# The end of a graph attention stage: where a normalised row is scaled, weighed and added

## The chip, the cores and the metric

One core of a Trainium2 chip runs the whole program, two layers of a graph network, as one launch. The metric is the device time of an execution in microseconds (us), from its first to its last instruction and what lies around them; less is better. The engines are TensorE (PE), VectorE (DVE), ScalarE (ACT), GpSimd (POOL) and SyncE (SP), whose queue issues most DMAs.

## The reference, cut to what matters

The second layer adds to each node's row x (3125 nodes, 256 features) the result of an attention over 50000 edges and that of a linear attention with two norms. Of `reference()` this much bears on the change:

```python
def rmsnorm(x, w):
    ms = jnp.mean(x * x, axis=-1, keepdims=True)
    return w * (x * jax.lax.rsqrt(ms + EPS_NORM))

h = x + linear_attention(rmsnorm(x, w_norm1), w_qkv, w_out, b_out)
return h + rmsnorm(h, w_norm2)
...
x = x + _L1_gnn_ref(xn, edge_index, ...) + _L1_mix_ref(xn[None], ...)[0]
x = x + _L1_ffn_ref(_layernorm(x, axis=-1)[None], ...)[0]
```

`_L1_gnn_ref` is the attention over the edges, with a bias that is added to every row. The last product, `w_norm2 * (h * rsqrt(mean(h*h) + eps))`, is the one whose place changes.

## The kernel before

The program is a row of stages, and each ends in a barrier of all engines. The change lies in `stage_edges1`, the second layer's edges; `stage_ffn1` follows it.

**Turns.** The edges are sorted by target and lie in 488 tiles of 128. A turn works on 8 tiles (`TG`), so there are 61 turns, 0 to 60, with a ring of 4 buffers (`RING`). GpSimd fetches each tile's rows with one indirect DMA (L2384); four waits a turn tie it to TensorE's progress in earlier turns. Each engine goes through the turns by the same helper, `turns`, with its own `step(i, j, u)`: turns 1 to 48 come from a hardware loop or stand before it, those behind are written out one by one, and there `i` is a known number (`known(i)`). On VectorE `step(i)` marks the scores (`mark`, L2408), reads the spread scores of turn i-1 (`scores`, L2414 to L2421), weighs (`weigh`, L2440, which waits for ScalarE's exponential), prepares the addition (`ready_to_add`, L2428), and raises the running maxima (`raise_tops`, L2445 to L2482) with the additions of turn i-2 between (L2435). On ScalarE `step(i)` takes the exponential of turn i-1 (L2685), copies a one-hot (L2655), keeps the 8 sums of turn i-3 (`keep_sums`, L2650), copies a turned one-hot (L2641) and takes the scale (L2694). TensorE turns, adds up (L2730) and spreads (L2738). ScalarE has three steps behind turn 60 for the sums that are still out, VectorE two.

**The linear attention** goes along with the turns: in turns 1 to 51 one of 25 tiles of 125 rows is worked on every second turn (`mixing`). VectorE keeps h in `normed` and adds it to x (`add_mix`, L2550, L2552); ScalarE sums its squares into `ms` (`add_squares`, L2670). In turns 53 to 57 VectorE adds the bias of the edge attention to five tiles of x each (`add_gbias`, L2558; `GBIAS_FROM` is 53, `NB` and `TB` are 5).

**The end.** When all 488 sums are kept, VectorE forms the difference of each node's own edge (L2604 to L2609), ScalarE its exponential (L2703), and VectorE averages in two halves (L2612 to L2625). After each half SP issues four writes of averages to memory (L2368), and at the end SP waits for all eight. The norm stands behind: ScalarE takes the root of the mean square (L2705), VectorE the reciprocal (L2629), then 25 times `normed * scale * n2` (L2633, one per tile of 256 features) and one addition of all 6400 columns to x (L2635). Order on one engine is by semaphores too: `o.done` counts an instruction up, `o.settle` waits for the count.

**The next stage** loads the averages (SP, L2912), VectorE adds them to x (L3024) and takes statistics (L3038, L3012 to L3031), ScalarE a root (L2945) and the normalised rows (L2950), and GpSimd adds these rows up (L2939). Later ScalarE takes more roots (L2982) between Gelu activations.

Of the kernel before, what the change touches and what calls it, by code (L numbers as in the profile page):

```python
# [13 lines left out]
ALU = mybir.AluOpType  # L14
ACT = mybir.ActivationFunctionType
# [5 lines left out]
NP = 125  # L21
TN = 25
D = 256
# [22 lines left out]
TB = 5  # L46
NB = TN // TB
# [58 lines left out]
def wait_alone(eng, sem, value):  # L106

    eng.wait_ge(sem, value)
    eng.nop(nofuse=True)


def spread(ap, *shape):

    return ap.to_broadcast(list(shape))
# [2074 lines left out]
def stage_edges1(nc, a, k):  # L2189
# [7 lines left out]
    with ExitStack() as ctx:  # L2197
        m = Memory(nc, ctx, "e1")
# [10 lines left out]
        wout, bout, n2, normed, kvz = k["wout_p1"], k["bout_p1"], k["n2"], k["normed"], k["kvz"]  # L2209
# [6 lines left out]
        eps6 = m.sb("eps6", [P, 1])  # L2216
        rec, rms, gbias = k["rec"], k["rms"], k["gbias"]
        GBIAS_FROM = 2 * TN + 3
# [28 lines left out]
        scale = m.sb("scale", [P, RING, TG])  # L2247
# [57 lines left out]
        s_x = m.sem("x_added")  # L2305
        s_sq = m.sem("mix_squares")
        s_var = m.sem("mix_variance")
        s_v = m.sem("vector_steps")
        block = ctx.enter_context(nc.Block(no_gpsimd_drain=True))

# [18 lines left out]
        def known(i):  # L2329
            return isinstance(i, int)  # L2330
# [10 lines left out]
        def a_tile(t):  # L2341
            return not known(t) or 0 <= t < TN

        def row_of(t3, t):
            return t3[:, bass.ds(t, 1), :].rearrange("p a d -> p (a d)")
# [25 lines left out]
        @block.gpsimd  # L2371
        def _(pool):
            for i in range(TURNS):
                j = (i - 1) % RING
                for q in range(TG):
                    if q == 0 and i >= RING:
                        wait_alone(pool, s_agg, i - RING + 1)
                    if q == TG // 4 and i >= 3:
                        wait_alone(pool, s_S, i - 2)
                    if q == TG // 2 and i >= 2:  # L2380
                        wait_alone(pool, s_mT, i - 1)
                    if q == 3 * TG // 4 and i >= 1:
                        wait_alone(pool, s_hT, i)
                    pool.indirect_dma_start(  # L2384
                        out=rows[:, j, q, :], out_offset=None, in_=k["table1"],
                        in_offset=bass.IndirectOffsetOnAxis(ap=rec[:, i * TG + q, 0:1].bitcast(U32), axis=0)
                    ).then_inc(s_rows[j], 16)

        @block.vector
        def _(dve):  # L2390
            o = Order(dve, s_v)
            v = nc.vector
# [161 lines left out]
            def add_gbias(u):  # L2554
                if u == 0:
                    dve.wait_ge(s_x, TN)
                xs = k["x"][:, u * TB:(u + 1) * TB, :]
                o.done(v.tensor_tensor(xs, xs, spread(gbias.unsqueeze(1), NP, TB, D), ALU.add))  # L2558
# [9 lines left out]
            def step(i, j, u):  # L2568
                over = u is None
                before, two_before = (j - 1) % RING, (j - 2) % RING  # L2570
                adds = not (known(i) and i < 2)

                def add(q):
                    if adds:
                        add_tile(i - 2, two_before, q)

                if not over:
                    mark(i, j, u)
                if not (known(i) and (i < 1 or i > TURNS)):
                    scores(i - 1, before)  # L2580
                if not over:
                    one_hot(i + 1, (j + 1) % RING)
                if not (known(i) and (i < 1 or i > TURNS)):
                    weigh(i - 1, before)
                if adds:
                    ready_to_add(i - 2, two_before)
                if not over:
                    raise_tops(i, add)
                    mixing(i, j, u, odd, even)
                    if known(i) and GBIAS_FROM <= i < GBIAS_FROM + NB:  # L2590
                        add_gbias(i - GBIAS_FROM)
                else:
                    for q in range(TG):
                        add(q)
# [17 lines left out]
            for part in PARTS:  # L2612
# [10 lines left out]
                o.done(v.reciprocal(w, w))  # L2623
                o.settle()
                v.tensor_tensor(acc[:, part, 0:HD], acc[:, part, 0:HD], spread(w, P, n, HD), ALU.mult).then_inc(s_done, 1)  # L2625

            rs = k["ms"]
            dve.wait_ge(s_var, 1)
            o.done(v.reciprocal(rs, rs))  # L2629
            o.settle()  # L2630
            dve.wait_ge(s_x, TN)
            for t in range(TN):
                o.done(v.scalar_tensor_tensor(normed[:, t, :], normed[:, t, :], rs[:, t:t + 1], n2, ALU.mult, ALU.mult))  # L2633
            o.settle()
            o.done(v.tensor_tensor(k["x"][:], k["x"][:], normed, ALU.add))  # L2635

        @block.scalar
        def _(act):
            def keep_hot(i, j):
                act.wait_ge(s_hT, i + 1)  # L2640
                nc.scalar.activation(hotT[:, j % 2], ps_hT[:], ACT.Copy).then_inc(s_hTk, 1)  # L2641

            def keep_sums(i, j):

                wait_alone(act, s_acc, i * TG + TG)
                for q in range(TG):
                    block_of = act.value_load(k["bin1"][0:1, bass.ds(i * TG + q, 1)], min_val=0, max_val=G1_BINS - 1)
                    if not (known(i) and i == 0 and q == 0):
                        wait_alone(act, s_keep, i * TG + q)
                    nc.scalar.activation(acc[:, bass.ds(block_of, 1), :].rearrange("p a w -> p (a w)"), state[:, j, q, :],  # L2650
                                         ACT.Copy).then_inc(s_keep, 1)

            def over_heads(i, q):
                wait_alone(act, s_hot, i + 1)
                nc.scalar.activation(hot4[:, q % 2].rearrange("p t (h n) -> p t h n", h=H), spread(hot[:, q].unsqueeze(2), P, TG, H, B1),  # L2655
                                     ACT.Copy).then_inc(s_hot4, 1)

            def stage_q(t):
                if not (known(t) and t == 0):
                    wait_alone(act, s_num, t)  # L2660
                nc.scalar.activation(q, k["qT"][:, bass.ds(t, 1), :, :].rearrange("p a c n -> p (a c) n"), ACT.Copy).then_inc(s_q, 1)

            def keep_attT(t):
                if a_tile(t):
                    wait_alone(act, s_attT, t + 1)
                    nc.scalar.activation(attT, ps_attT, ACT.Copy).then_inc(s_attTk, 1)

            def add_squares(t):
                wait_alone(act, s_h, t + 1)
                nc.scalar.activation(square, row_of(normed, t), ACT.Square, accum_out=k["ms"][:, bass.ds(t, 1)]).then_inc(s_sq, 1)  # L2670

            def odd(t):
                if a_tile(t - 1):
                    add_squares(t - 1)

            def even(t):
                if a_tile(t + 1):
                    stage_q(t + 1)

            def step(i, j, u):  # L2680
                if u is not None:
                    mixing(i, j, u, lambda t: None, keep_attT)
                if not (known(i) and (i < 1 or i > TURNS)):
                    act.wait_ge(s_sc, i)
                    nc.scalar.activation(ex[:], score[:], ACT.Exp).then_inc(s_ex, 1)  # L2685
                if u is not None:
                    over_heads(i + 1, (j + 1) % RING)
                if not (known(i) and i < 3):
                    keep_sums(i - 3, (j - 3) % RING)
                if u is not None:  # L2690
                    mixing(i, j, u, odd, even)
                    keep_hot(i + 1, (j + 1) % RING)
                    act.wait_ge(s_spr, i + 1)
                    nc.scalar.activation(scale[:, j, :], drop[:], ACT.Exp).then_inc(s_scale, 1)  # L2694

            act.wait_ge(s_binT, 1)
            nc.scalar.activation(turned[:], ps_mT[0:G1_BINS, 1, 0:2 * P].rearrange("p (a b) -> p a b", a=2), ACT.Copy).then_inc(s_binTk, 1)
            act.wait_ge(s_const, 2)
            over_heads(0, RING - 1)
            keep_hot(0, RING - 1)  # L2700
            turns(act, step, range(3))
            act.wait_ge(s_end, 1)
            nc.scalar.activation(own[:], own[:], ACT.Exp).then_inc(s_oe, 1)  # L2703
            act.wait_ge(s_sq, TN)
            nc.scalar.activation(k["ms"], k["ms"], ACT.Sqrt, scale=1.0 / D, bias=eps6[0:NP, :]).then_inc(s_var, 1)  # L2705

        @block.tensor
        def _(pe):
# [606 lines left out]
```

## Time and profile before

| what | us |
|---|---|
| three runs | 3210.48, 3213.81, 3217.33 |
| median | 3213.81 |
| the profiled execution, its own time | 3210.26 |
| its span, first to last instruction | 3208.5 |
| VectorE busy | 1958.2 (61%) |
| TensorE busy | 1884.6 (59%) |
| GpSimd busy | 1697.5 (53%) |
| ScalarE busy | 1020.0 (32%) |

The span is what the rows below lie in; 1.8 us of the execution lie around it. The stage of the change takes about 2067 to 2978 us of it. A timeline's row has the start, the duration, the engine, the line of the kernel, the operation, what it writes and reads, and in brackets how long the engine idled before it and for whom. A row of stretches has the stretch, its length, the busy time and count of PE, PEld (weight loads), DVE, ACT and POOL, TensorE's granted clock, the busy share of the DMA engines and GB/s. Rows of GpSimd's own work are rougher than others.

### The profile page before, as it was taken

The numbers are of one execution on the slowest core, as the hardware profiler recorded it, in microseconds if no ns is written. First come the engines' busy times: TensorE is split into PE (matmuls) and PEld (weight loads), VectorE is DVE, ScalarE is ACT, GpSimd is POOL, SyncE is SP. The second block draws the span as 40 slices with busy tenths as digits, with TensorE's granted clock in tenths as the row PEclk, the third lists the DMA queues.
The fourth block names the chain that finished last, engine by engine and source line by source line (L and its number), as shares of the span: only waits on it lengthen the run. The fifth ranks groups of instructions, "written<-read, shape, count | busy, mean of one in ns | idle before, by whom it ended". The sixth has DMA issues, their size and how long they took to land. (4 is left out here: it accounts for less than half of the span.)

```text
span 3208.5 us, 52353 instructions
## 1 busy us (share of the span) xinstructions
PE 1884.6 (59%) x11708; PEld 1339.5 (42%) x11709; DVE 1958.2 (61%) x6206; ACT 1020.0 (32%) x2747; POOL 1697.5 (53%) x1693
## 2 busy tenths in 40 slices
PE   0045555646666666655888808656665666662499
PEld 0022332534444444450677705434444444441377
DVE  8667677357777777784333336656666666667534
ACT  0012222224444444444322215323333333332432
POOL 4667777436666666605565664165555555561200
PEclk9986776877777777766999959855555555555699
DMA  7000000043222223305222230223222222532501
GB/s 200 2 7 10 10 11 11 1 159 87 83 85 86 85 85 85 86 11 191 75 84 80 79 113 24 52 81 82 75 80 79 76 76 79 105 98 50 155 8 33
DMA packets 169038, 230.93 MB, mean 72 GB/s; under 512 B 72072, under 2 KB 127060, under 8 KB 168819
## 3 DMA queue, kind: packets, MB, share of 16 engines
q0 software_dynamic: 69328, 139.28, 15.9%
q1 hardware_dynamic: 99616, 90.61, 9.8%
q8 instruction: 33, 0.54, 0.1%
q14 instruction: 61, 0.50, 0.1%
HBM read 190.39 MB, written 39.38 MB: 72 GB/s over the span
## 5 line engine op out<-in xcount | busy, mean ns | idle before, releaser
L2384 POOL DMA_INDIRECT e_rows<-mid_table,rec x488 | 493.6, 1012 | 401.0 <-issue 120.7
L1005 POOL DMA_INDIRECT e_rows<-mid_table,e_rec x440 | 443.0, 1007 | 302.8 <-issue 115.5
L255 POOL DMA_INDIRECT mid_sorted<-p_record,p_row x391 | 411.6, 1053 | 210.5 <-issue 111.7
L1191 PE MATMUL e_ps_A<-e_rows,e_hot 128*125 128x260 f32 x880 | 328.2, 508 | 1.5 <-DVE e_rows L1047 1.5
L255 POOL DMA_INDIRECT mid_sorted<-keep_record,keep_row x231 | 226.8, 982 | 181.1 <-PE x_ps_h L1711 80.6
L2730 PE MATMUL e_ps_A<-e_rows,room 128*32 128x65 f32 x3904 | 194.9, 310 | 162.1 <-issue 159.1
L2650 ACT ACTIVATE room<-room 128x66 f32 x488 | 125.0, 256 | 338.3 <-issue 210.9
L2730 PEld LDWEIGHTS e_ps_A<-e_rows,room 128*32 128x32 f32 x3904 | 137.0, 161 | 215.3 <-issue 214.0
L1176 PE MATMUL e_ps_T<-e_identb,e_hot 128*125 128x128 bf16 x440 | 86.6, 290 | 230.7 <-DVE e_hot L1028 153.4
L1191 PEld LDWEIGHTS e_ps_A<-e_rows,e_hot 128*125 128x125 f32 x880 | 198.9, 251 | 29.6 <-DVE e_rows L1047 2.4
L1681 DVE TENSOR_SCALAR x_hT<-x_ps_h,keep_b1T 128x128 f32<-128x128 f32 x256 | 72.1, 344 | 206.1 <-PE x_ps_y L1720 191.1
L1711 PE MATMUL x_ps_h<-x_xT,x_w 128*128 128x128 f32 x1024 | 132.4, 284 | 47.9 <-ACT x_xT L1614 44.8
L2722 PE MATMUL e_ps_mT<-keep_ident,room 128*128 128x128 f32 x488 | 116.4, 419 | 69.2 <-DVE room L2408 64.1
L1176 PEld LDWEIGHTS e_ps_T<-e_identb,e_hot 128*125 128x125 bf16 x440 | 53.0, 170 | 244.5 <-DVE e_hot L1028 161.7
L1047 DVE TENSOR_TENSOR e_rows<-e_rows 128x512 f32<-128x512 f32 x220 | 150.8, 685 | 4.2 <-ACT e_rows L1149 3.2
L1711 PEld LDWEIGHTS x_ps_h<-x_xT,x_w 128*128 128x128 f32 x1024 | 122.3, 195 | 70.7 <-issue 70.5
L149 DVE TENSOR_TENSOR_SCAN p_running<-p_ones,p_first,p_mask 128x391 f32<-128x391 f32 (+1 forms) x125 | 119.5, 1000 | 35.1 <-issue 29.5
L842 PE MATMUL p_ps_kv<-p_v,p_k 125*128 (+1 forms) x100 | 44.8, 594 | 160.6 <-ACT p_k L558 143.2
L1141 ACT ACTIVATE acc<-e_state 125x260 f32 x220 | 92.3, 420 | 143.5 <-issue 93.6
L1622 ACT ACTIVATE x_w<-w 128x1024 f32 x64 | 67.6, 1057 | 217.4 <-PE x_ps_h L1711 206.8
L2435 DVE SCALAR_TENSOR_TENSOR room<-room,e_scale,e_ps_A 128x65 f32<-128x65 f32 x488 | 135.4, 277 | 0.5
L2722 PEld LDWEIGHTS e_ps_mT<-keep_ident,room 128*128 128x128 f32 x488 | 94.1, 220 | 78.7 <-issue 78.7
(610 smaller groups left out, 4614.1 us busy)
## 6 DMA issues: line engine op xcount, KB each, us to landing
mid_expert_in<-p_zrow SPq DMA_DIRECT2D x1, 8192.0 KB
w<-in_L_ffn_w SPq DMA_DIRECT2D x16, 512.0 KB
x_w<-in_L_ffn_w SPq DMA_DIRECT2D x16, 512.0 KB
x_y<-in_L_ffn_b SPq DMA_DIRECT2D x64, 128.0 KB
x_xs<-mid_expert_in SPq DMA_DIRECT2D x64, 128.0 KB
mid_expert_out<-x_y SPq DMA_DIRECT2D x64, 128.0 KB
f_w_all<-in_L_ffn_W SPq DMA_DIRECT2D x16, 512.0 KB
e_rows<-mid_table,rec POOLq DMA_INDIRECT x488
```

Source lines behind the costliest of these rows:

```text
L149: o.done(o.eng.tensor_tensor_scan(runnings[:, j], one, masks[:, j], first[:, bass.ds(b + j, 1)], ALU.mult, ALU.add))
L255: pool.indirect_dma_start(out=to, out_offset=bass.IndirectOffsetOnAxis(ap=row[:, t:t + 1].bitcast(U32), axis=0), in_=record[:, t, :], in_o ...
L1005: pool.indirect_dma_start(out=rows[:, s % RING * 2 + j, :], out_offset=None, in_=k["table"], in_offset=bass.IndirectOffsetOnAxis(ap=rec[:, ...
L1047: nc.vector.tensor_tensor(r, r, spread(w, P, 2, H, HD), ALU.mult).then_inc(s_wm, 1)
L1176: last = nc.tensor.transpose(ps_T[q % 2][0:NP, j, 0:P], halves[:, :, 1], identb[:])
L1191: last = nc.tensor.matmul(ps_A[0:NP, q % 4, 0:ROW], hot[:, q * 2 + j, :], rows[:, q * 2 + j, :], start=j == 0, stop=j == 1)
L1711: last = nc.tensor.matmul(ps_h[q % 2][:, f, :], w1[:, c, f * P:(f + 1) * P], xT[:, q % 2, c, :], start=c == 0, stop=c == DC - 1)
L2384: pool.indirect_dma_start(out=rows[:, j, q, :], out_offset=None, in_=k["table1"], in_offset=bass.IndirectOffsetOnAxis(ap=rec[:, i * TG + q ...
L2435: v.scalar_tensor_tensor(state[:, j, q, 0:W1], before, scale[:, j, q:q + 1], sums_of(j)[:, q // HALF, q % HALF * W1:(q % HALF + 1) * W1], ...
L2650: nc.scalar.activation(acc[:, bass.ds(block_of, 1), :].rearrange("p a w -> p (a w)"), state[:, j, q, :], ACT.Copy).then_inc(s_keep, 1)
L2722: last = nc.tensor.transpose(ps_mT[:, q // HALF, q % HALF * P:(q % HALF + 1) * P], marked[:, q, :], k["ident"][:])
L2730: last = mm(sums_of(j)[h * B1:(h + 1) * B1, q // HALF, at:at + W1], weight[:, q, h * B1:(h + 1) * B1], rows[:, j, q, h * W1:(h + 1) * W1], ...
```

## The change

The norm is taken apart and put among the turns. ScalarE takes the root in turn 53 instead of behind the last turn; VectorE takes the reciprocal in turn 54; ScalarE multiplies five tiles of `normed` by their scales in each of turns 55 to 59, as copies with a scale; and GpSimd, once its last gather is issued and the 25 copies are done, multiplies all of `normed` by `n2` and adds it to x, in two instructions of 125 x 6400. VectorE's L2629 to L2635 fall away. Four semaphores tie these together: `mix_scales`, `mix_scaled`, `bias_added` (VectorE raises it in turn 58, when the biases are in x) and `mix_weighted`.

```diff
--- before.py
+++ after.py
@@ -2305,6 +2305,10 @@
         s_x = m.sem("x_added")
         s_sq = m.sem("mix_squares")
         s_var = m.sem("mix_variance")
+        s_rs = m.sem("mix_scales")
+        s_scaled = m.sem("mix_scaled")
+        s_gbias = m.sem("bias_added")
+        s_n2 = m.sem("mix_weighted")
         s_v = m.sem("vector_steps")
         block = ctx.enter_context(nc.Block(no_gpsimd_drain=True))
 
@@ -2386,6 +2390,14 @@
                         in_offset=bass.IndirectOffsetOnAxis(ap=rec[:, i * TG + q, 0:1].bitcast(U32), axis=0)
                     ).then_inc(s_rows[j], 16)
 
+            x = k["x"]
+            pool.wait_ge(s_scaled, TN)
+            nc.gpsimd.tensor_tensor(normed, normed, spread(n2.unsqueeze(1), NP, TN, D), ALU.mult).then_inc(s_n2, 1)
+            pool.wait_ge(s_n2, 1)
+            pool.wait_ge(s_gbias, 1)
+            nc.gpsimd.tensor_tensor(x[:], x[:], normed, ALU.add).then_inc(s_n2, 1)
+            pool.wait_ge(s_n2, 2)
+
         @block.vector
         def _(dve):
             o = Order(dve, s_v)
@@ -2589,6 +2601,12 @@
                     mixing(i, j, u, odd, even)
                     if known(i) and GBIAS_FROM <= i < GBIAS_FROM + NB:
                         add_gbias(i - GBIAS_FROM)
+                    if known(i) and i == GBIAS_FROM + 1:
+                        dve.wait_ge(s_var, 1)
+                        v.reciprocal(k["ms"], k["ms"]).then_inc(s_rs, 1)
+                    if known(i) and i == GBIAS_FROM + NB:
+                        o.settle()
+                        dve.sem_inc(s_gbias, 1)
                 else:
                     for q in range(TG):
                         add(q)
@@ -2623,16 +2641,6 @@
                 o.done(v.reciprocal(w, w))
                 o.settle()
                 v.tensor_tensor(acc[:, part, 0:HD], acc[:, part, 0:HD], spread(w, P, n, HD), ALU.mult).then_inc(s_done, 1)
-
-            rs = k["ms"]
-            dve.wait_ge(s_var, 1)
-            o.done(v.reciprocal(rs, rs))
-            o.settle()
-            dve.wait_ge(s_x, TN)
-            for t in range(TN):
-                o.done(v.scalar_tensor_tensor(normed[:, t, :], normed[:, t, :], rs[:, t:t + 1], n2, ALU.mult, ALU.mult))
-            o.settle()
-            o.done(v.tensor_tensor(k["x"][:], k["x"][:], normed, ALU.add))
 
         @block.scalar
         def _(act):
@@ -2692,6 +2700,15 @@
                     keep_hot(i + 1, (j + 1) % RING)
                     act.wait_ge(s_spr, i + 1)
                     nc.scalar.activation(scale[:, j, :], drop[:], ACT.Exp).then_inc(s_scale, 1)
+                    if known(i) and i == GBIAS_FROM:
+                        act.wait_ge(s_sq, TN)
+                        nc.scalar.activation(k["ms"], k["ms"], ACT.Sqrt, scale=1.0 / D, bias=eps6[0:NP, :]).then_inc(s_var, 1)
+                    if known(i) and GBIAS_FROM + 2 <= i < GBIAS_FROM + 2 + NB:
+                        first = (i - GBIAS_FROM - 2) * TB
+                        if first == 0:
+                            act.wait_ge(s_rs, 1)
+                        for t in range(first, first + TB):
+                            nc.scalar.activation(normed[:, t, :], normed[:, t, :], ACT.Copy, scale=k["ms"][:, t:t + 1]).then_inc(s_scaled, 1)
 
             act.wait_ge(s_binT, 1)
             nc.scalar.activation(turned[:], ps_mT[0:G1_BINS, 1, 0:2 * P].rearrange("p (a b) -> p a b", a=2), ACT.Copy).then_inc(s_binTk, 1)
@@ -2701,8 +2718,6 @@
             turns(act, step, range(3))
             act.wait_ge(s_end, 1)
             nc.scalar.activation(own[:], own[:], ACT.Exp).then_inc(s_oe, 1)
-            act.wait_ge(s_sq, TN)
-            nc.scalar.activation(k["ms"], k["ms"], ACT.Sqrt, scale=1.0 / D, bias=eps6[0:NP, :]).then_inc(s_var, 1)
 
         @block.tensor
         def _(pe):
```

## Rows read from the trace of the kernel before

**Rows 1.** The stage's end in stretches: length, busy us (instructions), PEclk, DMA, GB/s.

```profile
2878.00:2891.00 13.00, 7.88 (x88) 5.50 (x88) 9.41 (x32) 4.36 (x13) 9.23 (x9) 0.50 0.32 88
...
2904.00:2912.00 8.00, 4.60 (x88) 3.74 (x88) 7.64 (x31) 4.07 (x13) 0.00 (x0) 0.71 0.00 0
...
2936.00:2960.00 24.00, 0.00 (x0) 0.00 (x0) 23.14 (x15) 1.95 (x4) 0.00 (x0) 0.50 0.33 67
2960.00:2978.00 18.00, 0.00 (x0) 0.00 (x0) 17.05 (x28) 0.00 (x0) 0.00 (x0) 0.50 0.42 89
```

**Rows 2.** Timeline of the tail: start, us, engine, line, out<-in, idle before.

```profile
2936.10 0.26 DVE L2604 TENSOR_TENSOR e_zend<-e_own,e_to 128x98 f32<-128x98 f32 x1 [10.87 <-ACT room L2650]
...
2956.59 3.43 DVE L2625 TENSOR_TENSOR room<-room 128x3136 f32<-128x3136 f32 x1
2959.93 0.31 DVE L2629 RECIPROCAL keep_ms<-keep_ms 125x25 f32<-125x25 f32 x1
2960.27 9.98 DVE L2633 SCALAR_TENSOR_TENSOR acc<-acc,keep_ms,n 125x256 f32<-125x256 f32 x25
2970.29 6.82 DVE L2635 TENSOR_TENSOR keep_x<-keep_x,acc 125x6400 f32<-125x6400 f32 x1
```

**Rows 3.** SP's instructions at L2197, the end of the stage.

```profile
L2197 SPq EVENT_SEMAPHORE  x2: 17/17/17, 2972.1 to 2977.4; - x2
L2197 SPq COMPARE_BRANCH  x1: 33/33/33, 2971.9 to 2971.9; - x1
```

**Rows 4.** ScalarE by line and form: count, busy us, mean ns, idle before.

```profile
L2661 ACT ACTIVATE keep_record<-q_room 128x250 f32 x22 | 9.0, 408 | 0.0
...
L2705 ACT ACT_TABLE_LOAD x1 | 1.3, 1283 | 0.0
...
L2705 ACT ACTIVATE keep_ms<-keep_ms,e_eps 125x25 f32<-125x25 f32 x1 | 0.3, 317 | 0.0
```

**Rows 5.** The table loads at L2982: ns min/median/max, first and last start.

```profile
L2982 ACT ACT_TABLE_LOAD  x4: 1283/1283/1283, 3088.0 to 3167.2; - x4
```

**Rows 6.** Timeline of ScalarE, turns 53, 58 and 59, and the next stage.

```profile
2838.16 0.23 ACT L2685 ACTIVATE e_ex<-e_score 128x32 f32<-128x32 f32 x1 [4.79 <-DVE e_score L2421]
...
2902.92 0.23 ACT L2685 ACTIVATE e_ex<-e_score 128x32 f32<-128x32 f32 x1 [5.98 <-DVE e_score L2421]
...
2911.09 0.23 ACT L2685 ACTIVATE e_ex<-e_score 128x32 f32<-128x32 f32 x1 [0.90 <-DVE e_score L2421]
...
2993.58 2.57 ACT L2950 ACTIVATE f_rows<-keep_x,f_back,f_rstd 125x256 f32<-125x256 f32 x5 [1.70 <-DVE f_back L3031]
...
3185.80 0.30 ACT L2982 ACTIVATE f_rstdu<-f_rstdu,keep_eps 125x5 f32<-125x5 f32 x1 [17.32 <-DVE f_rstdu L3020]
```

**Rows 7.** Timeline of GpSimd: its last gather and additions of the next stage.

```profile
2899.24 0.95 POOL L2384 DMA_INDIRECT e_rows<-mid_table,rec  x1 [0.30 <-issue]
2991.68 1.84 POOL L2939 TENSOR_TENSOR f_added<-f_rows 125x256 f32<-125x256 f32 x1 [91.49 <-ACT f_rows L2950]
...
2993.60 0.72 POOL L2939 TENSOR_TENSOR f_added<-f_added,f_rows 125x256 f32<-125x256 f32 x1
...
2995.20 0.73 POOL L2939 TENSOR_TENSOR f_added<-f_added,f_rows 125x256 f32<-125x256 f32 x1
```

**Rows 8.** GpSimd by line and form: a fill of one column.

```profile
L3306 POOL MEMSET const-float32-0.0<- 128x1 f32 x1 | 0.1, 98 | 0.3 <-issue 0.3
```

**Rows 9.** Timeline of VectorE: turn 60, and the next stage.

```profile
2911.36 1.23 DVE L2440 TENSOR_TENSOR room<-e_hot,e_ex 128x1024 f32<-128x1024 bf16 x1
...
2912.57 0.25 DVE L2445 TENSOR_TENSOR e_spreads<-e_tos,e_headsel 128x96 bf16<-128x96 bf16 x1
...
2990.67 0.17 DVE L3012 TENSOR_TENSOR f_mean<-f_st 125x5 f32<-125x5 f32 x1
...
2991.45 1.49 DVE L3024 TENSOR_TENSOR keep_x<-keep_x,f_rows 125x1280 f32<-125x1280 f32 x1
...
2995.22 0.74 DVE L3012 TENSOR_TENSOR f_mean<-f_st 125x5 f32<-125x5 f32 x1
```

## What the change is predicted to do

> **What bounds the kernel now.** One core runs the program, and the stages follow each other, so I read the stage that the change touches. I began with its end cut into stretches [rows 1]. In the turns up to 2891 us GpSimd is busy 9.2 us in each 13 us: it issues the gathers, and these pace the turns (their row stands for six alike). From 2904 on GpSimd has nothing. From 2936 on only VectorE works (23.1 of 24 us, then 17.1 of 18 us): this tail is VectorE's alone.
>
> Next the timeline of the tail [rows 2]. VectorE waits 10.87 us until ScalarE has kept the last sums, starts L2604 at 2936.10, ends the averages of the second half (L2625) at 2960.02, and then does what the change takes away: L2629, the 25 rows of L2633 (9.98 us) and the add L2635 (6.82 us), to 2977.11.
>
> Then the queue that writes the averages [rows 3]. SP waits for its eight writes and reaches its branch out of the stage at 2971.9. There it meets a barrier that opens at 2977.4. So behind VectorE's last 17 us lies a second end, 11.9 us after L2625. Taking all of L2629 to L2635 off VectorE is worth 2977.1 - 2971.9 = **5.2 us and no more**.
>
> **The change part by part.**
>
> *ScalarE, turn 53: the root moves from L2705.* It needs a table load and the exponentials of turn 54 need one back: 1.28 + 0.32 + 1.28 = 2.9 us [rows 4]. A load doesn't stand behind the wait of the instruction it serves: the last of the four at L2982 begins at 3167.2 and ends at 3168.5 [rows 5], and an L2982 that needs it runs only at 3185.80, after 17.32 us of idling [rows 6]. In turn 53 ScalarE sits idle for 4.79 us ahead of its next exponential [rows 6], so the 2.9 us are covered; uncovered they would cost 2.9 us once. Next stage's first root will now load its own table, behind that stage's opening barrier and well ahead of its input: nothing, at most 1.3 us.
>
> *VectorE, turn 54: the reciprocal.* 0.31 us [rows 2]. VectorE is busy 9.4 us of such a turn of 13 [rows 1], so 0.31 us lie in its idle time; without that cover they cost 0.31 us. All of VectorE's next turn is queued behind its wait for the root, but the root is done by about 2833.4 + 1.6 = 2835.0, in the turn before: zero.
>
> *ScalarE, turns 55 to 59: 25 copies.* The nearest row is five activations of the same size with a pointer scale in 2.57 us [rows 6]; from below five copies of 0.41 us [rows 4], 2.0 us. I take 2.57, the form with a scale. In turns 55 to 58 ScalarE idles 5 to 6 us ahead of the exponential behind them, between the 4.79 of turn 53 and the 5.98 of turn 58 [rows 6]: covered (uncovered, 2.57 us a turn). In turn 59 only 0.90 us is idle, since the last gather is past and the turns run faster: the copies run from about 2910.3 to 2912.9, and the exponential that began at 2911.09 begins some **1.7 us late** (1.1 at the lower price). ScalarE is never idle again until its last kept sum, so without anything else the tail would start 1.7 us later.
>
> *GpSimd: two instructions of 125x6400.* Its last gather is issued at 2899.24 [rows 7], but it waits for the 25 copies, so it starts at about 2912.9, and the second follows the first. Nothing is queued behind them on GpSimd until the next stage's first addition at 2991.68 [rows 7]; the SP queue isn't moved. Their price is not in the trace. An addition of 125x256 takes GpSimd 0.72 us [rows 7], a fill of one column 0.10 us [rows 8], so 0.62/256 = 2.42 ns a column, and an estimate of 6400 x 2.42 ns + 0.1 = **15.6 us each**. Bounds: 25 x 0.72 = 18.0 us above; below VectorE's own 6.82 us for that addition [rows 2]. I stay near GpSimd's row. The Trainium skill (GPSIMD Engine Reference, Elementwise side-by-side cycle accounting) gives 4497 ns for 2048 columns of this operation; an estimate from that page is 14.05 us each, and the sum below would be +24.5.
>
> *What they do to VectorE.* This is the step on which the sign hangs. In the next stage, where GpSimd adds rows, VectorE's additions become long [rows 7, 9]: L3012 takes 0.17 us with GpSimd idle and 0.74 us when it starts at 2995.22, 0.02 us behind a GpSimd addition of 0.73 us; it ends at 2995.96, 0.03 us after GpSimd's. The other way round, GpSimd's first addition, issued at 2991.68 while L3024 runs (1.49 us), takes 1.84 us instead of 0.72: it ends at 2993.52, 0.58 us after L3024. So the two hold each other out for a whole instruction of 0.7 to 1.5 us, and I carry that to 15.6 us. The Trainium skill (SBUF — State Buffer, Who interferes with whom) says that the shared pair is locked for the whole instruction and the loser fully blocks, for VectorE instructions with two SBUF inputs. The rows of 0.7 us agree; the profile of before has no instruction of 15 us to show it there.
>
> Now turn 60 [rows 9]. GpSimd's first begins at 2912.9. VectorE waits for the exponential until 2913.0 and then comes to L2440, an instruction with two inputs like L3012 and L3024. It starts when GpSimd's first ends: 2912.9 + 15.6 = 2928.5, to 2929.7. GpSimd's second is by then issued, waits for L2440 as its addition of 2991.68 waited for L3024, and runs next: 2929.7 + 15.6 = 2945.3. VectorE's next, L2445, two inputs again, began at 2912.57 before and begins at 2945.35: **32.8 us late**. ScalarE has little to do meanwhile, for the sums it still keeps are VectorE's, and so is the scale that it waits for; none of the 32.8 us comes back. From then on GpSimd is silent and the rest keeps its length. The second end comes at 2971.9 + 32.8 = 3004.7 against 2977.1: 32.8 - 5.2 = **+27.6 us**. With 6.82 us each it is 15.2 - 5.2 = +10.0; with 18.0 us 37.6 - 5.2 = +32.4.
>
> Sum on the profiled execution: 3210.26 + 27.6 = 3237.9. The median of the three runs lies 3.55 us above that execution; from there it is 3241.4. I take 3240.
>
> **The rivals.**
>
> 1. *VectorE is not held for a whole long instruction:* GpSimd yields between pieces, or its reads leave gaps. Then GpSimd is through by about 2944, nobody waits for it, and the stage ends with the writes: 5.2 - 1.7 = 3.5 us gained, 3206.8 from the profiled execution, 3210.3 from the median. Place: L2440 and L2445 of turn 60. It decides if these two together lose under 5 us. For it: no row shows a GpSimd addition above 0.75 us that ran unhindered, so none shows what a long one does. Against: the covered L3012 ends 0.03 us behind GpSimd's end, so nothing was yielded in that one. Chance 0.20.
>
> 2. *Only the first instruction falls on the path:* VectorE goes on after L2440 and GpSimd's second gets its turn only when VectorE waits for ScalarE. VectorE is then 17.1 us late, its 10.87 us wait begins at 2942.3, GpSimd's second lies in it to 2957.9, 4.7 us past the start of L2604: 21.8 - 5.2 = +16.6, 3226.9. Against: GpSimd's second is issued while L2440 runs, so it stands first. Chance 0.06.
>
> 3. *Faster by more than the gain that the writes allow:* 5.2 us is 0.16%; more than 0.2% would need the writes to end sooner, for which nothing speaks, or the spread of the runs (6.9 us among three) to help. That ScalarE's copies lengthen all five turns (5 x 2.57 - 5.2 = +7.7) is spoken against by ScalarE's idle times [rows 6]. Both small.
>
> **How the numbers follow.** A measurement of this kernel can tell about 0.2% (6.4 us) from no change. The forecast has 0.70, with rival 2 slower has 0.76; rival 1 is the same, 0.20; faster 0.04. The forecast's own range is 3220 (3210.26 + 10.0) to 3246 (3213.81 + 32.4). It and rival 2 leave more than 2 in 10 out, so the range goes down into rival 1, to 3208.
>
> **What would show it.** In the profile after: the two GpSimd rows, their starts near 2913 and durations near 15.6 us; in VectorE's turn 60 two instructions of two inputs, L2440 and one of L2428 to L2457, of some 15 us each (if these keep 1.2 and 0.25 us, rival 1 holds); L2604 at about 2969 (rival 1: 2938); no VectorE work behind L2625; and SP's branch out of the stage 11.9 us after L2625, as before. Wrong would be the step on turns 55 to 58 if their exponentials began later, and that on table loads if one stood between an exponential and the score it waits for. The prediction fails as a whole if L2604 starts within 2 us of 2936.

## The result and the profile after

The changed kernel is slower: 3235.53 us in the median of 11 runs against 3218.32 us for 11 of the kernel before; the ratio is 1.0062 with a 95% interval of 1.0043 to 1.0081, that is 20.0 us (13.8 to 26.1); the medians themselves lie 17.2 us apart. The profiled execution took 3239.32 us, 29.1 more than that of before, but 5.75 us of these were there when the stage's first turn took its first exponential (2106.06 against 2100.31 us): two executions differ by so much ahead of the change. So times in the stage are taken here from turn 58's exponential, the last one that both kernels reach alike; it began at 2902.92 before [rows 6] and at 2908.79 after.

The timeline of VectorE after, from turn 60's weighing on, answers to rows 9 and 2:

```profile
2918.49 14.69 DVE L2452 TENSOR_TENSOR room<-e_hot,e_ex 128x1024 f32<-128x1024 bf16 x1 [1.24 <-ACT e_ex L2693]
2933.11 13.64 DVE L2440 COPY room<-e_tops 128x8 f32<-128x8 f32 x1
2946.66 0.24 DVE L2457 TENSOR_TENSOR e_spreads<-e_tos,e_headsel 128x96 bf16<-128x96 bf16 x1
2946.83 1.21 DVE L2465 TENSOR_REDUCE e_most<-e_ps_mT 128x8 f32<-128x1024 f32 x1
...
2970.22 0.26 DVE L2622 TENSOR_TENSOR e_zend<-e_own,e_to 128x98 f32<-128x98 f32 x1 [10.88 <-ACT room L2658]
...
2990.72 3.43 DVE L2643 TENSOR_TENSOR room<-room 128x3136 f32<-128x3136 f32 x1
```

L2452 is the weighing that was L2440 (1.23 us), L2440 the copy of 128x8 that was L2428; together they lose 13.46 + 13.47 us. The first instruction of the tail, L2622, waits the same 10.88 us for ScalarE as before: nothing was made up. Behind the averages (L2643) VectorE has no work left in the stage. GpSimd's timeline after, answering to rows 7:

```profile
2905.61 0.96 POOL L2388 DMA_INDIRECT e_rows<-mid_table,rec  x1 [0.30 <-issue]
2918.43 13.68 POOL L2395 TENSOR_TENSOR acc<-acc,n 125x6400 f32<-125x6400 f32 x1 [11.87 <-ACT acc L2711]
2932.18 14.53 POOL L2398 TENSOR_TENSOR keep_x<-keep_x,acc 125x6400 f32<-125x6400 f32 x1
```

It is idle for 11.87 us after its last gather, then starts 0.06 us ahead of L2452. L2452 ends 1.07 us after the first instruction does, the copy 0.04 us after the second. The second's 14.53 us contain its own wait for L2452. SP's instructions at the stage's end, answering to rows 3:

```profile
L2197 SPq EVENT_SEMAPHORE  x2: 17/17/17, 3006.0 to 3006.1; - x2
L2197 SPq COMPARE_BRANCH  x1: 33/33/33, 3005.8 to 3005.8; - x1
```

The writes now end the stage: SP's branch comes 11.65 us after the averages, and the barrier opens at once. ScalarE's timeline in turns 53, 58 and 59, answering to rows 6:

```profile
2838.94 1.28 ACT L2705 ACT_TABLE_LOAD   x1
2840.24 0.32 ACT L2705 ACTIVATE keep_ms<-keep_ms,e_eps 125x25 f32<-125x25 f32 x1
2840.57 1.28 ACT L2693 ACT_TABLE_LOAD   x1
2843.95 0.23 ACT L2693 ACTIVATE e_ex<-e_score 128x32 f32<-128x32 f32 x1 [2.10 <-DVE e_score L2433]
...
2908.79 0.23 ACT L2693 ACTIVATE e_ex<-e_score 128x32 f32<-128x32 f32 x1 [3.61 <-DVE e_score L2433]
...
2916.25 2.10 ACT L2711 ACTIVATE acc<-acc,keep_ms 125x256 f32<-125x256 f32 x5
2918.24 0.22 ACT L2693 ACTIVATE e_ex<-e_score 128x32 f32<-128x32 f32 x1
```

Both table loads run ahead of the exponential's wait, of which 2.10 us are left. Five copies take 2.10 us, and turn 59's exponential comes 9.45 us after turn 58's instead of 8.17: 1.28 us late. These 1.28 us and the 13.46 + 13.47 us of turn 60 are all of the 28.2 us by which VectorE's tail starts later.

### The profile page after: what moved, and what is told of

Same layout as the page of the kernel before. It is cut to its first block and busy times, and to the rows that moved or that the text cites. A ratio compares the mean times of both kernels' runs of the same rounds, so it can differ in the third digit from the quotient of the medians.

```text
span 3237.6 us, 52358 instructions
## 1 busy us (share of the span) xinstructions
PE 1886.7 (58%) x11708; PEld 1341.4 (41%) x11709; DVE 1967.7 (61%) x6180; ACT 1033.7 (32%) x2774; POOL 1729.7 (53%) x1695
```

## The experiments

In every profile the same two distances were read: from turn 58's exponential to the tail's first instruction on VectorE (before: 2936.10 - 2902.92), and to the opening of the barrier (SP's last row at the stage's end; before: 2977.4 - 2902.92). A kernel without a ratio was run once; single times scatter by more than most of these differences (3201.20 to 3224.24 us for the kernel before), so of these only the stage is compared.

| kernel | tail's first, us | barrier, us | against before | ratio (95%) |
|---|---|---|---|---|
| before | 33.2 | 74.5 | | |
| changed | 61.4 | 97.3 | +22.8 | 1.0062 (1.0043 to 1.0081) |
| no GpSimd work | 34.5 | 70.6 | -3.9 | 0.9985 (0.9971 to 0.9999) |
| one instruction | 47.9 | 84.0 | +9.5 | |
| 5 + 5 pieces | 58.9 | 95.0 | +20.5 | |
| 25 + 25 pieces | 39.2 | 81.9 | +7.4 | 1.0020 (1.0004 to 1.0035) |
| 25 + 25, spaced | 39.3 | 78.6 | +4.1 | |
| 25 + 25, swapped | 39.2 | 81.9 | +7.4 | |
| behind the averages | 34.5 | 86.2 | +11.7 | |
| two fills | 41.0 | 77.1 | +2.6 | |
| VectorE alone, early | 33.2 | 69.1 | -5.4 | 0.9974 (0.9958 to 0.9991) |

**GpSimd's two instructions left out.**

```diff
             pool.wait_ge(s_scaled, TN)
-            nc.gpsimd.tensor_tensor(normed, normed, ..., ALU.mult).then_inc(s_n2, 1)
-            pool.wait_ge(s_n2, 1)
             pool.wait_ge(s_gbias, 1)
-            nc.gpsimd.tensor_tensor(x[:], x[:], normed, ALU.add).then_inc(s_n2, 1)
-            pool.wait_ge(s_n2, 2)
```

> The changed kernel with GpSimd's two long instructions left out (the multiplication by the norm's weight and the addition to x are not done); ScalarE's copies, the early root and reciprocal stay. Theory (GpSimd's instructions hold VectorE out): turn 60 has its old length, so from turn 58's exponential to the first instruction of the tail it is 33.2 us as before plus the 1.3 us by which the copies delay turn 59, about 34.5 (61.4 in the changed kernel); the stage ends with the writes, about 4 us sooner than in the kernel before, ratio near 0.999. Rival (the copies and waits on ScalarE stretch the end of the turns): the 61.4 us stay, and the ratio stays near 1.006.

Measured: 34.5 us to the tail, the end 3.9 us sooner, ratio 0.9985. The rest of the change, ScalarE's copies, the early root and all its waits, costs the 1.3 us of turn 59 and nothing more. The whole loss is GpSimd's two instructions.

**One instruction instead of two.**

```diff
-            nc.gpsimd.tensor_tensor(normed, normed, ..., ALU.mult).then_inc(s_n2, 1)
-            pool.wait_ge(s_n2, 1)
...
-            pool.wait_ge(s_n2, 2)
+            pool.wait_ge(s_n2, 1)
```

> The changed kernel with only the second of GpSimd's two instructions, the addition (the multiplication by the norm's weight is left out). Theory: VectorE loses one GpSimd instruction instead of two, some 13.5 us: from turn 58's exponential to the tail about 34.5 + 13.5 = 48 us, the stage ends about 9 us later than before. Only one VectorE instruction of turn 60 is long. Rival (only a pair is held, or what is held is VectorE's copy alone): 34.5 or 61.4 us.

Measured: 47.9 us, 13.5 more than without GpSimd; the barrier 9.5 us later than before. Its timeline of VectorE shows the weighing long and the copy behind it at 0.16 us:

```profile
2921.78 14.67 DVE L2450 TENSOR_TENSOR room<-e_hot,e_ex 128x1024 f32<-128x1024 bf16 x1 [1.24 <-ACT e_ex L2691]
2936.38 0.16 DVE L2438 COPY room<-e_tops 128x8 f32<-128x8 f32 x1
```

**Pieces.** The two instructions were cut into 5 + 5 (groups of five tiles, some 2.9 us each) and 25 + 25 (single tiles, 0.72 us each); the diff is of the latter.

```diff
-            nc.gpsimd.tensor_tensor(normed, normed, spread(n2.unsqueeze(1), NP, TN, D), ALU.mult).then_inc(s_n2, 1)
+            for t in range(TN):
+                nc.gpsimd.tensor_tensor(normed[:, t, :], normed[:, t, :], n2, ALU.mult).then_inc(s_n2, 1)
...
-            nc.gpsimd.tensor_tensor(x[:], x[:], normed, ALU.add).then_inc(s_n2, 1)
+            for t in range(TN):
+                nc.gpsimd.tensor_tensor(x[:, t, :], x[:, t, :], normed[:, t, :], ALU.add).then_inc(s_n2, 1)
```

> GpSimd's two instructions cut into 5 + 5 of five tiles each, about 2.8 us each, 28 us in all. Theory (one VectorE instruction passes per GpSimd instruction): VectorE has more than ten two-input instructions in turn 60, so all ten pieces stand in its way: about 10 x 2.8 = 28 us less what VectorE does meanwhile with one input (some 3 us), tail 57 to 62 us after turn 58's exponential, nearly as in the changed kernel (61.4). Several VectorE instructions of turn 60 take about 3 us each. Rival (the loss falls with the length of a piece): about half, 48 us or less.

> GpSimd's two instructions cut into 25 + 25 of one tile of 256 columns each, about 0.72 us each and 0.8 from start to start, 40 us in all. Theory (a hold lasts one GpSimd instruction, and VectorE gets one in between): VectorE advances by one two-input instruction or copy per piece; turn 60 and the scores behind it have about 21 of these, so some 21 x 0.72 = 15 us are lost, tail at about 34.5 + 15 = 49 us after turn 58's exponential, the stage ends 9 to 12 us later than before, ratio near 1.003. No VectorE instruction of turn 60 is longer than about 2 us. Rival (what costs is the whole of GpSimd's work, however it is cut): 61.4 us or more, ratio 1.006 or above.

With 5 + 5 pieces the expectation held (58.9 us): in turn 60 one VectorE instruction after another takes the length of a piece. VectorE's timeline there:

```profile
2919.62 3.90 DVE L2456 TENSOR_TENSOR room<-e_hot,e_ex 128x1024 f32<-128x1024 bf16 x1 [1.25 <-ACT e_ex L2697]
2923.45 2.87 DVE L2444 COPY room<-e_tops 128x8 f32<-128x8 f32 x1
...
2932.19 2.72 DVE L2480 TENSOR_TENSOR e_z<-e_tops,e_tos 128x8 f32<-128x8 f32 x1
...
2935.10 2.77 DVE L2484 SCALAR_TENSOR_TENSOR e_z<-e_z 128x16 f32<-128x16 f32 x1
...
2937.99 2.72 DVE L2487 CAST e_z<-e_z 128x8 bf16<-128x8 f32 x1
```

With 25 + 25 pieces the end is +7.4 us and the ratio 1.0020, a little below what was expected, but the way there was a miss: only 4.8 us are lost up to the tail, not 15, because a VectorE instruction waits only for what is left of a piece (small ones take 0.5 to 0.7 us instead of 0.16 to 0.26). Two of them from VectorE's timeline of turn 60:

```profile
2916.27 0.50 DVE L2482 SCALAR_TENSOR_TENSOR e_z<-e_z 128x16 f32<-128x16 f32 x1
...
2919.54 0.74 DVE L2459 TENSOR_TENSOR e_spreads<-e_z,e_headsel 128x96 bf16<-128x96 bf16 x1
```

Another 6.64 us go into the first instruction of the tail, which no expectation had. Two more runs asked why.

> The 25 + 25 pieces again, but GpSimd waits for each piece before it issues the next. In the run without these waits VectorE got a turn after every piece in turn 60, and none during the last ten pieces, 0.68 us from start to start, over which its first instruction of the tail took 6.90 us. Theory (pieces that follow without a gap can keep VectorE out): with a gap behind each piece the first instruction of the tail takes under 1.1 us, and the tail's other instructions at most 0.8 us more each while pieces last; turn 60 is as in the run without waits, tail at 38 to 40 us after turn 58's exponential. Rival (the gap doesn't matter, the kind of instruction does): the first instruction of the tail is held for the rest of the pieces again, 7 us or more.

```diff
                 nc.gpsimd.tensor_tensor(normed[:, t, :], normed[:, t, :], n2, ALU.mult).then_inc(s_n2, 1)
+                pool.wait_ge(s_n2, t + 1)
...
                 nc.gpsimd.tensor_tensor(x[:, t, :], x[:, t, :], normed[:, t, :], ALU.add).then_inc(s_n2, 1)
+                pool.wait_ge(s_n2, TN + t + 1)
```

> The 25 + 25 pieces without waits between, the 25 additions first and the 25 multiplications behind them (so the rows are added before they are weighed, which is another sum). Theory (it is the additions, 0.68 us from start to start, that leave VectorE no turn): VectorE's first held instruction of turn 60 is held for most of the additions, 15 to 18 us, tail at about 50 us after turn 58's exponential, and its first instruction of the tail is short. Rival (it is the place: the instruction of the tail, or the end of the run of pieces): turn 60 as in the run before, tail at about 39 us, and the first instruction of the tail is held for some 7 us.

The diff of the swapped run puts the 25 additions in front of the 25 multiplications. First the tail's start on VectorE in the timeline of the plain pieces:

```profile
2940.40 6.90 DVE L2624 TENSOR_TENSOR e_zend<-e_own,e_to 128x98 f32<-128x98 f32 x1 [9.95 <-ACT room L2660]
2947.22 0.32 DVE L2625 TENSOR_TENSOR e_zend<-room,e_to 128x98 f32<-128x98 f32 x1
```

GpSimd's timeline in the same run, with its 25 additions in one row:

```profile
2930.14 17.04 POOL L2400 TENSOR_TENSOR keep_x<-keep_x,acc 125x256 f32<-125x256 f32 x25
```

The same in the timeline of the spaced pieces:

```profile
2919.39 0.33 DVE L2624 TENSOR_TENSOR e_zend<-e_own,e_to 128x98 f32<-128x98 f32 x1 [10.03 <-ACT room L2660]
...
2920.74 0.67 DVE L2629 TENSOR_TENSOR e_own<-e_zend 128x98 f32<-128x98 f32 x1
2921.83 3.59 DVE L2636 TENSOR_TENSOR q_room<-q_room,e_own 128x3185 f32<-128x3185 f32 x1 [0.42 <-ACT e_own L2722]
```

And in that of the swapped ones:

```profile
2912.69 6.90 DVE L2624 TENSOR_TENSOR e_zend<-e_own,e_to 128x98 f32<-128x98 f32 x1 [9.95 <-ACT room L2660]
```

With a gap behind each piece the instruction takes 0.33 us, and later ones lose up to 0.5 us each. The pieces wait in their turn: beside VectorE's averages one takes up to 3.84 us instead of 0.72. Swapping changes nothing, 6.90 us again: it isn't the kind of GpSimd instruction. By then GpSimd had run some fifteen pieces 0.68 us apart with no VectorE instruction between. The ten that passed before VectorE had its turn were all that were left: the last ends at 2947.18, the held instruction 0.12 us later. So in these runs a hold lasted over several GpSimd instructions that followed without a gap, to the end of GpSimd's work; whether more pieces would have made it longer, no run shows. In turn 60, with most pieces 0.68 to 0.69 us apart, a waiting VectorE instruction got its turn at the end of the piece. Its size is not what decides, as L2459 with its 96 columns got a turn there too. What does stays open.

**GpSimd behind the averages.**

```diff
             pool.wait_ge(s_scaled, TN)
+            pool.wait_ge(s_done, len(PARTS))
```

> GpSimd waits, besides, until VectorE has averaged both halves. Theory: turn 60 has its old length, every VectorE instruction of it too; tail at 34.5 us after turn 58's exponential; GpSimd's two instructions run alone, 13.7 us each, behind the averages and end the stage: 1.3 + 27.5 us after the old place of the averages' end, that is about 11.7 us later than the kernel before ended it. Rival (GpSimd's instructions are long only because VectorE disturbs them): 7 us each, and the stage ends no later than before.

Measured as expected: 34.5 us to the tail, the barrier 11.7 us later than before. GpSimd's timeline shows both instructions at their length with VectorE idle, so it is not VectorE that makes them long:

```profile
2973.64 13.66 POOL L2396 TENSOR_TENSOR acc<-acc,n 125x6400 f32<-125x6400 f32 x1 [60.73 <-DVE room L2644]
2987.38 13.65 POOL L2399 TENSOR_TENSOR keep_x<-keep_x,acc 125x6400 f32<-125x6400 f32 x1
```

**Fills instead of multiplication and addition.**

```diff
-            nc.gpsimd.tensor_tensor(normed, normed, ..., ALU.mult).then_inc(s_n2, 1)
+            nc.gpsimd.memset(normed, 0.0).then_inc(s_n2, 1)
...
-            nc.gpsimd.tensor_tensor(x[:], x[:], normed, ALU.add).then_inc(s_n2, 1)
+            nc.gpsimd.memset(normed, 0.0).then_inc(s_n2, 1)
```

> GpSimd's two instructions replaced by two fills of the same 6400 columns, which read nothing (the norm's weight and the addition to x are left out, and the scaled rows are overwritten). A fill of 256 columns takes 0.31 us, so one of these about 5.4 us. Theory A (two-input instructions of VectorE are held by GpSimd instructions that read; copies and scalings from one input by those that write, too): the weighing of turn 60 keeps its 1.23 us, the copy behind it is held to the end of a fill; tail up to 34.5 + 2 x 5.4 = 45 us after turn 58's exponential. Theory B (whatever GpSimd does, two-input instructions wait): the weighing itself takes some 5 us. Theory C (a fill holds nothing): 34.5 us.

GpSimd's timeline in this run:

```profile
2911.04 5.43 POOL L2396 MEMSET acc<- 125x6400 f32 x1 [11.84 <-ACT acc L2711]
2916.53 5.43 POOL L2398 MEMSET acc<- 125x6400 f32 x1
```

And VectorE's:

```profile
2911.14 1.23 DVE L2452 TENSOR_TENSOR room<-e_hot,e_ex 128x1024 f32<-128x1024 bf16 x1 [1.25 <-ACT e_ex L2693]
2912.28 4.22 DVE L2440 COPY room<-e_tops 128x8 f32<-128x8 f32 x1
2912.35 4.15 DVE L2457 TENSOR_TENSOR e_spreads<-e_tos,e_headsel 128x96 bf16<-128x96 bf16 x1
...
2916.57 0.17 DVE L2469 TENSOR_TENSOR e_most<-e_most,e_owns 128x8 f32<-128x8 f32 x1
...
2916.88 0.24 DVE L2473 TENSOR_TENSOR_SCAN e_tops<-e_same,e_tops,e_most 128x8 f32<-128x8 f32 x1
...
2917.22 0.16 DVE L2476 TENSOR_TENSOR e_z<-e_tops,e_tos 128x8 f32<-128x8 f32 x1
...
2917.93 4.06 DVE L2483 CAST e_z<-e_z 128x8 bf16<-128x8 f32 x1
2918.00 3.99 DVE L2484 TENSOR_TENSOR e_drop<-e_z 128x8 f32<-128x8 f32 x1
...
2922.05 0.17 DVE L2487 TENSOR_TENSOR e_left<-e_z 128x8 f32<-128x8 f32 x1
```

The rows fit theory A, and neither B nor C. The weighing, with two inputs, keeps 1.23 us under the first fill; the copy behind it ends at 2916.50, 0.03 us after that fill. The two-input instructions shown from 2916.57 to 2917.22 run at 0.16 to 0.24 us under the second fill; then the cast, one input again, is held to 2921.99, 0.03 us after the second. L2457 and L2484 have two inputs and are long all the same, 4.15 and 3.99 us. Each begins 0.07 us behind the copy or the cast and ends with it, so they are read as standing in line behind it; no run shows that by itself. The tail comes at 41.0 us, 6.5 us later than without GpSimd's work, since all that is queued behind the copy and the cast waits with them. The Trainium skill (SBUF — State Buffer, Who interferes with whom) draws the line there: a VectorE instruction with two SBUF inputs contends with a GpSimd instruction that reads and not with one that only writes, and copies and casts can contend too, without a second input. These rows agree, and the 13.6 us of the changed kernel show its whole-instruction hold at that length.

**VectorE does it itself, earlier.** The 25 copies and GpSimd's part go; the early root and reciprocal stay.

```diff
+            dve.wait_ge(s_rs, 1)
+            for t in range(TN):
+                o.done(v.scalar_tensor_tensor(normed[:, t, :], normed[:, t, :], k["ms"][:, t:t + 1], n2, ALU.mult, ALU.mult))
             dve.wait_ge(s_keep, G1_N)
...
                 v.tensor_tensor(acc[:, part, 0:HD], ...).then_inc(s_done, 1)
+            o.done(v.tensor_tensor(k["x"][:], k["x"][:], normed, ALU.add))
```

> The early root and reciprocal are kept, ScalarE's copies and GpSimd's two instructions are taken out: VectorE does the 25 weighed rows itself, ahead of its wait for the last kept sums, and the addition of 6400 columns behind the second half's averages. Theory (the end of the stage is the writes, 11.9 us after the averages, and VectorE has 10.9 us of idle time ahead of the tail): the rows take 10.0 of the 10.9 us, the tail starts where it did, 33.2 us after turn 58's exponential; the addition ends about 5 us ahead of the writes, and the stage ends 5.2 us sooner than before, ratio 0.9984. Rival (the rows delay the tail, or the root's table loads in turns 53 and 54 cost): gain below 2 us, ratio 1.000.

VectorE's timeline of the tail in this run:

```profile
2936.77 9.98 DVE L2609 SCALAR_TENSOR_TENSOR acc<-acc,keep_ms,n 125x256 f32<-125x256 f32 x25
2947.72 0.26 DVE L2611 TENSOR_TENSOR e_zend<-e_own,e_to 128x98 f32<-128x98 f32 x1 [0.98 <-ACT room L2648]
...
2971.56 6.82 DVE L2633 TENSOR_TENSOR keep_x<-keep_x,acc 125x6400 f32<-125x6400 f32 x1
```

And SP's instructions at the stage's end:

```profile
L2197 SPq EVENT_SEMAPHORE  x2: 17/17/17, 2983.5 to 2983.6; - x2
L2197 SPq COMPARE_BRANCH  x1: 33/33/33, 2983.3 to 2983.3; - x1
```

The rows take 9.98 us of what was a wait of 10.87, and 0.98 of it is left. The tail starts at 33.2 us as before, the addition ends at 2978.38, 4.9 us ahead of SP's branch, and the barrier opens 5.4 us sooner. This version beats both kernels: ratio 0.9974 (0.9958 to 0.9991); the 5.4 us read in the stage, 0.17%, lie in that interval.

## Why the prediction was right, and where it was off

The sign and the cause were right: two VectorE instructions of turn 60 stand still for the length of GpSimd's two, and the second end of the stage gives back 5.2 us. The measured +20.0 us (13.8 to 26.1) and the +22.8 us read in the stage lie below the +27.6 of the sum, and inside its bounds of +10.0 and +32.4. That the 3240 us forecast lie only 4.5 us above the measured median is in part luck: they were added up from 3210 and 3214 us, and the kernel before came out at 3218.3 us in 11 runs, from where the sum gives 3245.9. Point by point:

- *The root, the loads, the reciprocal:* covered, as argued; turns 54 to 58 show no delay that stayed, as from the exponential of turn 53 to that of turn 58 it is 64.84 us after and 64.76 before. The next stage's load runs at 3006.9, 9 us ahead of its first root at 3015.9.
- *The copies:* 2.10 us a turn, not 2.57, and 1.28 us late in turn 59, not 1.7; the activation with a bias was too dear a model.
- *GpSimd's price:* the term that was mis-sized. 13.68 us measured against 15.6, and 2 x 1.9 = 3.8 us of the 4.8 that the sum was too high; 0.4 more are the copies. From 256 to 6400 columns it is (13.68 - 0.72)/6144 = 2.11 ns a column, so 0.18 us of a short addition are not per column, where I took the 0.10 us of a one-column fill. The estimate of 14.05 us from the Trainium skill (GPSIMD Engine Reference, Elementwise side-by-side cycle accounting) lay nearer: 13.68 us measured, 0.4 us below it.
- *What is held second:* the copy in front of L2445 and not L2445 itself. The step asked for a two-input instruction, and a copy waits as well. The copy comes 0.1 us earlier, so the sum didn't feel it. The trace of before had a hint of it: L3018, with one input, takes 0.17 us with GpSimd idle, and 0.70 us at 2996.30, beside a GpSimd addition that began at 2996.22.
- *No time comes back:* right; the tail's wait for ScalarE was 10.88 us, as before.
- *The rivals:* that VectorE is not held for a long instruction is refuted by 14.69 and 13.64 us. That the second finds its way into a later gap didn't happen either.

## What to carry to other kernels

Work that is moved to an idle GpSimd isn't free for a VectorE that runs beside it: where GpSimd's long elementwise instructions read and VectorE comes to an instruction with two inputs, a copy or a cast, count GpSimd's time on VectorE's path, whole, unless VectorE is waiting anyway. Short pieces with a gap behind each made the same work cheaper here, +4.1 us in the stage instead of +22.8, but not a gain. Look first for a wait of the engine that has the work already: here 10.9 us of VectorE's own idle time took the 10.0 us of rows with no neighbour disturbed. And look for the second end of a stage before counting a gain: of 17 us taken off VectorE only 5.2 could ever be won, because the writes ended 11.9 us after the averages.

## What the runs showed of the hardware that was not expected

A copy of 8 columns (0.17 us) waits for a GpSimd instruction of 13.7 us, and for a fill that reads nothing. And GpSimd instructions that follow without a gap can hold VectorE beyond one of them: 6.90 us, the last ten instructions of 0.72 us, against 0.33 us when GpSimd waited for each.
